# Routing to experts and sending rows to them moved into the state-space stage of a two-layer kernel

## What was changed

- Each expert gets its own region of 8192 slots in `gathered`, so a token's slot needs only the counts so far. `gathered` grows from 272 to 1040 tiles. It is still zeroed in blocks of 8 tiles: 10 blocks at the start (34 before) and four in each of 30 attention batches.
- Routing is done for four tiles (one pair of batches) at a time inside the state-space stage: small operations of DVE, PE and ACT are put between the steps of the scan, for the pair before. The sends of the pair before that stand in POOL's program, eight per batch. The last two pairs are sent after the stage.
- After the stage a short computation finds which tile of which region each of the 272 loop iterations reads, and SP loads that tile's number from SBUF into a register (four at a time) before it issues the read.
- ACT makes 1+e and (1+e)-1, which POOL made. SP's DMA copies x3 into x_tok (POOL's copy before), and another DMA fills the x part of the rows (DVE's copy before). The residual y_mam stays in PSUM (out_ps) instead of SBUF. The transposed x3 of a pair is kept only for that pair.
- Router parameters are loaded at the start of the state-space stage. The experts' weights are still loaded at its end.

```diff
 FT = FF // P
 SLOT_TILES = TILES * TOP + EXPERTS
 OUTSIDE = 2 * TOKENS * TOP
+REGION = TOKENS
+REGION_TILES = REGION // P
+ALL_TILES = EXPERTS * REGION_TILES + EXPERTS
+RT = 4
+ROUTE = 18
...
         yg = carve(HALF, SEQ)
         dbl_s = carve(SEQ)
         reset = carve(SG, 1)
-        y_mam = carve(TPB, D)
         x3 = carve(TPB, D)
+        x3T = [None, carve(SEQ)]
         in_wt = carve(2 * INNER)
+        x3T[0] = in_wt[:, 0:INNER]
         tap_w = carve(TAPS, INNER)
...
             g_v = gathered.rearrange("(n t p) w -> n p t w", t=CLEAR, p=P)
-            for i in range(SLOT_TILES // CLEAR):
+            EACH = 4
+            early = ALL_TILES // CLEAR - EACH * (BATCH - 2)
+            for i in range(early):
                 sp.dma_start(g_v[i], zeros).then_inc(cleared, 16)
 
             with sp.Fori(0, BATCH // 2 - 1) as p:
@@ -467,8 +503,17 @@
                     sp.wait_ge(pj_full, USES * b + PROJ_AT[0] + 1)
                     sp.dma_start(x_in[j], x_v[bass.ds(b + 2, 1)].rearrange("o p t d -> p (o t) d")
                                  ).then_inc(x_loaded[j], 16)
+                    for i in range(EACH):
+                        sp.dma_start(g_v[bass.ds(EACH * b + early + i, 1)].rearrange("o p t w -> p (o t) w"), zeros
+                                     ).then_inc(cleared, 16)
 
             sp.wait_ge(ht_free, 1 + CHUNKS)
+            sp.dma_start(router, t["L1_ffn_rw"]).then_inc(r_loaded, 16)
+            sp.dma_start(keys_t, t["L1_ffn_keys"]).then_inc(r_loaded, 16)
+            sp.dma_start(rb_b, t["L1_ffn_rb"].partition_broadcast(P)).then_inc(r_loaded, 16)
+            r_v = t["router_constants"]
...
+            def store_x3(b):
+                wait_apart(sp, x3_done, TPB * (b + 1))
+                sp.dma_start(x_tok[:, bass.ds(TPB * b, TPB), :], x3).then_inc(x3_stored, 16)
+
+            def fill_x(r):
+
+                if not (isinstance(r, int) and r == 0):
+                    wait_apart(sp, sent, PER_PAIR * r)
+                wait_apart(sp, x3_stored, 16 * (2 * r + 2))
+                sp.dma_start(pay[:, :, 0:D], x_tok[:, bass.ds(RT * r, RT), :]).then_inc(pay_x, 16)
+
+            def mamba_sp(p, has_prev, routes, sends, last):
+                if sends:
+                    fill_x(p - 2)
+                if has_prev:
+                    store_x3(2 * p - 1)
+                broadcast_bc(p, 1, not has_prev)
+                store_x3(2 * p)
+                if not last:
+                    broadcast_bc(p + 1, 0, False)
+
+            broadcast_bc(0, 0, True)
+            mamba_pairs(sp, mamba_sp)
+            fill_x(LAST - 1)
+            store_x3(BATCH - 1)
             sp.wait_ge(x3t_free, BATCH)
...
             slots_v = gathered.rearrange("(n p) w -> n p w", p=P)
-            for j in range(2):
-                sp.wait_ge(sent[j], 16 * TOP * TILES // 2)
+            sp.wait_ge(sent, PER_PAIR * (LAST + 1))
+            sp.wait_ge(slots_known, 1)
 
             def load_slots(p, first, last):
+                row = nc.values_load_multi_w_load_instructions(tile_row[0:1, bass.ds(QUAD * p, QUAD)], engines=[mybir.EngineType.SP],
+                                                               min_val=0, max_val=ALL_TILES - 1,
+                                                               skip_runtime_bounds_check_because="it counts tiles up to the last region")[1]
                 for i in range(QUAD):
                     n = QUAD * p + i
 
                     wait_apart(sp, dest_step, 3 * (n - QUAD + 1))
-                    src = slots_v[n] if first or last else slots_v[bass.ds(n, 1)].rearrange("o p w -> p (o w)")
-                    sp.dma_start(xg[i], src).then_inc(xg_loaded[i], 16)
+                    sp.dma_start(xg[i], slots_v[bass.ds(row[i], 1)].rearrange("o p w -> p (o w)")).then_inc(xg_loaded[i], 16)
             pairs(sp, load_slots, SLOT_TILES // QUAD)
...
-            def batch(b, j, has_prev, has_next, has_second):
+            def find_logits(r):
+
+                pe.wait_ge(x3t_free, 2 * r + 2)
+                for i in range(RT):
+                    last = nc.tensor.matmul(lg_ps[:, i, :], x3T[i // TPB][:, i % TPB * P:(i % TPB + 1) * P], router,
+                                            start=True, stop=True)
+                last.then_inc(lg_full, 1)
+
+            def find_ranks(r):
+
+                pe.wait_ge(route_step, ROUTE * r + 6)
+                nc.tensor.matmul(rank_ps, tri, mask, start=True, stop=False)
+                for i in range(RT - 1):
+                    n = RT - 1 - i
+                    nc.tensor.matmul(rank_ps[:, i + 1:, :], ones_c, mask[:, i:i + 1, :].to_broadcast([P, n, EXPERTS]),
+                                     start=False, stop=False)
+                nc.tensor.matmul(rank_ps, ones_c, mask_sum.unsqueeze(1).to_broadcast([P, RT, EXPERTS]),
+                                 start=False, stop=True).then_inc(rank_full, 1)
+
...
                     in_proj_u(b + 2, 0)
                 sum_states(b, j, 5)
+                if routes:
+                    pe.wait_ge(yg_done, HALF * b + 1)
+                    if j == 0:
+                        find_logits(r)
+                    else:
+                        find_ranks(r)
...
                 nc.scalar.activation(sp_e, sp_e, ACT.Exp, scale=-1.0).then_inc(sp_exp, 1)
+                act.wait_ge(sp_exp, bb + 1)
+                nc.scalar.activation(sp_w, sp_e, ACT.Copy, bias=1.0).then_inc(sp_one, 1)
                 for h in range(HALF):
                     last = nc.scalar.activation(dt_s[j][:, h, :], dt_ps[:, h, :], ACT.Relu, bias=dt_bc[:, h:h + 1])
                 last.then_inc(sp_pos, 1)
+                act.wait_ge(sp_one, bb + 1)
+                nc.scalar.activation(sp_t, sp_w, ACT.Copy, bias=-1.0).then_inc(sp_back, 1)
 
             def softplus_ln(bb):
...
 
-            def store_x3t(b):
+            def store_x3t(b, j, r):
+
                 act.wait_ge(x3t_full, b + 1)
-                nc.scalar.copy(x_feat[:, bass.ds(b * SEQ, SEQ)], x3t_ps[:].rearrange("p a b -> p (a b)")).then_inc(x3t_free, 1)
-
-            def batch(b, j, has_prev, has_next):
+                ge(act, lg_full, r)
+                nc.scalar.copy(x3T[j], x3t_ps[:].rearrange("p a b -> p (a b)")).then_inc(x3t_free, 1)
+
+            def router_exp(r):
+                act.wait_ge(route_step, ROUTE * r + 3)
+                nc.scalar.activation(weight, weight, ACT.Exp).then_inc(rexp_done, 1)
...
             def residual(b):
 
                 dve.wait_ge(out_full, b + 1)
-                nc.vector.scalar_tensor_tensor(y_mam, x_tok[:, bass.ds(TPB * b, TPB), :], 2.0, out_ps,
...
                 dve.wait_ge(k_rstd, b + 1)
                 dve.wait_ge(k_var, TPB * (b + 1))
                 ge(dve, x3t_full, b)
-                ge(dve, x3_stored, b)
+                ge(dve, x3_stored, 16 * b)
                 for i in range(TPB):
-                    nc.vector.tensor_scalar(x3[:, i, :], y_mam[:, i, :], mv[:, i, 0:1], rstd[:, i:i + 1],
+                    nc.vector.tensor_scalar(x3[:, i, :], out_ps[:, i, :], mv[:, i, 0:1], rstd[:, i:i + 1],
                                             ALU.subtract, ALU.mult).then_inc(x3_done, 1)
 
...
+            def biased_logits(r):
+                dve.wait_ge(lg_full, r + 1)
+                nc.vector.tensor_tensor(logits[:, :, 0:EXPERTS], lg_ps, r_bias.unsqueeze(1).to_broadcast([P, RT, EXPERTS]),
+                                        ALU.add).then_inc(route_step, 1)
+
+            def largest(r):
+                wait_apart(dve, route_step, ROUTE * r + 1)
+                for i in range(RT):
+                    last = nc.vector.max(top8[:, i, :], logits[:, i, 0:EXPERTS])
+                last.then_inc(route_step, 1)
+
+            def below_largest(r):
+                dve.wait_ge(route_step, ROUTE * r + 2)
+                nc.vector.tensor_tensor(weight, logits[:, :, 0:EXPERTS], top8[:, :, 0:1].to_broadcast([P, RT, EXPERTS]),
+                                        ALU.subtract).then_inc(route_step, 1)
+                nc.vector.memset(top8[:, :, TOP:], FOUND).then_inc(route_step, 1)
+
+            def take_largest(r):
+                wait_apart(dve, route_step, ROUTE * r + 4)
+                for i in range(RT):
+                    last = nc.vector.match_replace(found[:, i, :], top8[:, i, :], logits[:, i, :], TAKEN)
+                last.then_inc(route_step, 1)
+
+            def find_mask(r):
+                dve.wait_ge(route_step, ROUTE * r + 5)
+                nc.vector.tensor_tensor(mask, found[:, :, 0:EXPERTS], logits[:, :, 0:EXPERTS],
+                                        ALU.not_equal).then_inc(route_step, 1)
+
+            def masked_weight(r):
+                dve.wait_ge(route_step, ROUTE * r + 6)
+                dve.wait_ge(rexp_done, r + 1)
+                nc.vector.tensor_tensor(chosen, mask, weight, ALU.mult).then_inc(route_step, 1)
+
+            def weight_sum(r):
+                dve.wait_ge(route_step, ROUTE * r + 7)
```

(212 more changed lines are left out.)

280 lines of the change are left out of this document (131 added, 149 removed).

## The computation

```python
x = layernorm(x + attention(x))                # 16 heads, causal, with a linear bias
x = layernorm(x + ffn(x))                      # gated, 512 wide, four products
x = layernorm(x + mamba_layer(x))              # below
x = layernorm(x + experts(x))                  # below

def mamba_layer(x):                            # returns x + out_proj(...)
    xc, z = silu(conv(in_proj(h))), ...        # h = layernorm(x) * g + b; 256 inner channels
    dt = softplus(dt_proj(...) + dt_proj_b)    # B, C: 16 states
    state[l] = exp(dt[l] * A) * state[l-1] + (dt[l] * xc[l]) * B[l]    # over 256 positions
    return x + out_proj((sum_s(state * C) + xc * D) * silu(z))

def experts(x):                                # 16 experts, the best 4 of each token
    logits = -sum((x[:, None, :] - keys) ** 2, -1) + x @ rw.T + rb
    topv, topi = top_k(logits, 4)
    w = softmax(topv)
    out_e = gelu(x @ w1[e].T + b1[e]) @ w2[e].T + b2[e]
    return sum_k(w[k] * out_{topi[k]})
```

## Where the time went without the edit

| what | us |
|---|---|
| median of 3 timed runs | 3717.44 (3710.31 to 3719.03) |
| the profiled execution | 3719.28, span 3717.4 |
| PE busy | 2746.6 (74%) |
| DVE busy | 2425.9 (65%) |
| ACT busy | 1873.8 (50%) |
| POOL busy | 1779.3 (48%) |
| indirect DMAs into `gathered`, busy on POOL | 249.0 (256 of them) |

### Profiler output for the unedited kernel

The page is one execution under the profiler, slowest core; times in us unless marked ns, Lnnn a source line. Parts: engine busy times, 40 slices in busy tenths (PEclk is TensorE's granted clock), DMA queues, the critical chain, the costliest instruction groups (busy, mean ns, idle before and its releaser), DMA issues.

```text
span 3717.4 us, 62844 instructions
## 1 busy us (share of the span) xinstructions
PE 2746.6 (74%) x17595; PEld 2173.1 (58%) x17690; DVE 2425.9 (65%) x4820; ACT 1873.8 (50%) x4665; POOL 1779.3 (48%) x1536
## 2 busy tenths in 40 slices
PE   5898898898899999577777777776300049999960
PEld 3566666666688888455555555554300049999960
DVE  2566656666424333499999999998500057777779
ACT  2566656666544444477777777774000025555530
POOL 1111211111235444478888887785177754444431
PEclk8899989999999999799999999998555579999985
DMA  9000000000000000233222333331311112222235
GB/s 277 22 6 4 4 4 6 4 4 3 1 1 0 0 0 0 102 137 136 122 121 122 136 136 136 136 132 67 96 55 53 54 55 63 63 64 63 64 95 166
DMA packets 148002, 252.12 MB, mean 68 GB/s; under 512 B 21056, under 2 KB 117324, under 8 KB 139633
## 3 DMA queue, kind: packets, MB, share of 16 engines
q1 hardware_dynamic: 131056, 216.87, 17.1%
q0 software_dynamic: 16896, 34.64, 2.8%
HBM read 192.66 MB, written 59.83 MB: 68 GB/s over the span
## 4 chain that ended last, share of the span: by engine, by line
DVE 22%; issue 14%; PE 13%; POOL 3%; DVEq 3%; ACT 2%; DMA 0%; POOLq 0%; SPq 0%; ACTq 0%
DVE ps L1387 13%; PE ps L902 5%; PE ps L911 5%; POOL gathered L1858 3%; DVEq L1571 2%; DVE arena L1397 2%; DVE arena L1579 1%; PE ps L814 1%; DVE arena L1428 1%; DVE arena L1645 1%; PE ps L823 1%; ACT ps L1126 1%; PE ps L879 1%; ACT L1117 1%; DVE arena L1650 0%
## 5 line engine op out<-in xcount | busy, mean ns | idle before, releaser
L814 PE MATMUL ps<-arena,cst 128*128 128x256 f32 x2048 | 540.7, 411 | 198.6 <-DVE arena L1397 198.5
L1789 POOL TENSOR_TENSOR arena<-arena 128x1024 f32<-128x1024 f32 x256 | 597.3, 2355 | 95.2 <-DVE ps L1387 87.9
L1181 ACT ACTIVATE arena<-ps,arena 128x128 f32<-128x128 f32 x1088 | 311.1, 369 | 642.3 <-PE ps L902 642.3
L1387 DVE TENSOR_TENSOR_SCAN ps<-ps,arena 128x1024 f32<-128x1024 f32 x256 | 585.7, 2288 | 7.6 <-POOL arena L1789 6.5
L814 PEld LDWEIGHTS ps<-arena,cst 128*128 128x128 f32 x2048 | 394.1, 201 | 329.6 <-DVE arena L1397 275.1
L1126 ACT ACTIVATE ps<-arena 128x255 f32<-128x255 f32 x1024 | 426.2, 462 | 0.8
L1868 POOL DMA_INDIRECT results<-arena x272 | 272.8, 1003 | 311.2 <-DVE arena L1603 186.4
L1685 POOL TENSOR_TENSOR qT<-arena 128x512 fp32r<-128x512 f32 x64 | 81.4, 1272 | 596.0 <-ACT arena L956 596.0
L962 ACT ACTIVATE arena<-ps,arena 128x128 f32<-128x128 f32 (+1 forms) x1024 | 347.4, 430 | 20.9 <-DVE arena L1223 20.9
L894 PE MATMUL ps<-cst,arena 128*128 128x128 f32 x272 | 74.6, 274 | 360.4 <-DMA arena<-gathered 360.4
L902 PE MATMUL ps<-arena 128*128 128x128 f32 x2176 | 294.1, 278 | 43.6 <-DVE arena L1579 38.5
(11 more groups left out here) (202 smaller groups left out, 5455.3 us busy)
## 6 DMA issues: line engine op xcount, KB each, us to landing
arena<-bc_rows SPq DMA_DIRECT2D x64, 2048.0 KB, 9.2
gathered<-arena SPq DMA_DIRECT2D x34, 544.0 KB, 7.7
arena<-gathered SPq DMA_DIRECT2D x272, 68.0 KB, 1.9
arena<-results SPq DMA_DIRECT2D x16, 1024.0 KB, 5.2
results<-arena POOLq DMA_INDIRECT x272
arena<-L_attn_x SPq DMA_DIRECT2D x32, 128.0 KB, 2.1
arena<-L_ffn_w SPq DMA_DIRECT2D x1, 4096.0 KB, 14.3
arena<-L_ffn_w SPq DMA_DIRECT2D x16, 256.0 KB, 5.1
```

The source lines that it names most:

```text
L814: last = nc.tensor.matmul(y_ps[h], ident, hc[q % RING_OUT][:, s, :], start=False, stop=quad == QUADS - 1 and s == SG - 1)
L1181: last_ = nc.scalar.activation(hid[i % 2][:, m, :], h_ps[i % 2][:, m, :], ACT.Gelu, bias=w_t[i][:, 2 * FF + m:2 * FF + m + 1])
L1387: nc.vector.tensor_tensor_scan(dA_ps[q % 2].rearrange("p s l -> p (s l)"), dA_ps[q % 2].rearrange("p s l -> p (s l)"), dBu[q % RING_IN].re ...
L1789: nc.gpsimd.tensor_tensor(dBu[q % RING_IN], b_all[j][:, SG * quad:SG * (quad + 1), :], du_s[:, h, :].unsqueeze(1).to_broadcast([P, SG, SEQ ...
```

## Measured

The edit saved 5.0% of the run time.

The changed kernel took 3532.55 us (median of 4 runs, 3503.52 to 3553.83) against 3717.56 us (3710.31 to 3719.03): ratio 0.9498, 95% interval 0.9466 to 0.9531, so about 185 us or 5% faster. Its profiled execution has a span of 3529.0 us.

| part of the span | before, us | after, us | difference |
|---|---|---|---|
| up to the first scan of the state-space stage | 1553.8 | 1545.3 | -8.5 |
| first to last scan | 1029.5 | 1209.8 | +180.3 |
| last scan to the first product of the expert loop | 431.0 | 74.4 | -356.6 |
| expert loop and last pass | 703.1 | 699.5 | -3.6 |

A forecast was written before the change was run, and what follows sets the result against it. Bounds: routing and sends with nothing useful overlapping behind the state-space stage, and DVE within it, with POOL becoming the limit after the change. 3717 - 350 + 105 - 24 = 3448, plus 12 for SP waits: 3460 us, between 3395 and 3555.

The forecast's parts named there:

- about 350 us: Behind the state-space stage: most of 408 us of routing and sends goes, about 60 us stay, saving about 350 us.
- POOL becomes the limit, 36 us a batch, 105 us given back: State-space stage: sends make POOL the limit at 36 us a batch; 28 batches times 3.7 us give back about 105 us.
- POOL's own sum: State-space stage: POOL's batch is 24.9 us of operations; eight sends at 1.29 us each make it 35.2 us.
- DVE gains 2.5 us of routing a batch and stays near 34 us: State-space stage: DVE gains some 2.5 us of routing a batch, less the normalisation's saving, and stays under POOL, near 34 us.
- The normalisation: DVE in the state-space stage: at 0.84 us an operation, slow for its size, it saves time by reading PSUM.
- ACT takes 1.2 us a batch at 74% busy, which costs nothing: State-space stage: ACT takes on 1.2 us a batch while 74% busy, at no cost in time.
- At the start minus 24 us: Kernel start: zeros no longer hold back an x load, for which PE waited 24.6 us, saving 24 us.
- The expert loop: Expert loop: its register loads hide behind a ring of four tiles.
- 12 us that were forecast for waits behind SP's longer queue: SP's queue: its greater length brings waits that add 12 us to the total.

## Review

### Why the prediction was right in its gain and wrong about the stage

The main cause of the gain: before, 256 indirect DMAs were issued one after the other behind the state-space stage with PE idle. The gap from the last scan to the first product of the expert loop was 431 us; without the sends, in the kernel before, it was 137 us; in the changed kernel it is 74 us. The prediction took about 350 us for this, and the traces show 357.

Half of the 74 us left, 37 us, passes between the first 16 of the last sends and the first product: SP issues the 19 loads of the experts' weights only behind the fill of the last rows, which waits for those sends (2793 to 2824 us). An earlier load was not tried.

The main cause of the loss, 180 us in the state-space stage: small DVE operations that take two inputs from SBUF, or copy within it, stand still while POOL's tensor operations run, and ACT's two new operations made DVE wait. Counted by what each adds to the length of the stage, the 180 us are 86 us in which routing was held, 41 us of its own work, 14 us of its waits for PE, 33 us in which the softplus minimum was held and 45 us of waits for ACT, less 27 us of the normalisation and 12 us of smaller changes. Point by point:

- **"POOL becomes the limit, 36 us a batch, 105 us given back."** This step failed: the stage went from 1030 to 1210 us, and DVE set it. In the changed kernel's stage POOL waited 118 us for DVE, and DVE 9 us for POOL, 6.5 of them at the first scan. With two of the routing tiles in PSUM and the same work on POOL the stage took 1141 us; with all sends taken out of it, POOL waited 160 us for DVE's scans, and the stage still took 1156 us. POOL's own sum was about right: 28 batches at 35.2 us and four at 24.9 are 1085 us, and POOL was busy 1009 us and paused another 52 us ahead of sends. But DVE took longer. So eight sends a batch, priced at 1.29 us each, cost some 0.24 us each, an estimate from one profile with them and one without.
- **"DVE gains 2.5 us of routing a batch and stays near 34 us."** This is the term that was mis-sized; the stage took 37.8 us a batch. Routing's own work was as forecast, 66 us in 30 batches, 2.2 us each, but it was held for more than that. In the changed kernel's stage the products, copies and additions of routing on SBUF have means of 0.44 to 1.74 us, but for one copy behind another (0.16 us), against about 0.2 us where one input lies in PSUM or POOL runs no tensor operation. Taking each group's busy time less its free time (0.16 to 0.21 us an operation), routing was held for 86 us; the softplus minimum, not edited, was held for another 35 us (55.8 us for 31, against 0.68 us each). As a test, 128 extra products of two 128x64 SBUF tiles in the kernel before cost 152 us (1.35 us each): the 96 that began inside a tensor operation of POOL ended 0.08 to 0.09 us after it, the other 32 took 0.21 us. 128 sums over one such tile at the same places cost 10 us (0.21 us each). Putting two of the routing tiles in PSUM took 74 us off the changed kernel.
- **The normalisation.** The prediction saw that 0.84 us was slow for its size and counted what reading PSUM saves; it fell to 0.40 us, 27 us over the stage. It did not ask why it had been slow. Before, 31 of its 64 operations took 1.33 to 1.34 us, and each ended just after a tensor operation of POOL; the others took 0.33 to 0.35 us. This spread in the trace before the change was the sign that DVE is held beside POOL, and it bore on every operation on SBUF that the change added.
- **"ACT takes 1.2 us a batch at 74% busy, which costs nothing."** Wrong. The two operations stood ahead of the decays that the scan of step 4 reads, and DVE's wait for ACT at the scans rose from 1.1 to 46.0 us. With the same operations behind those decays the wait was 6.0 us, the stage 40 us shorter, and the kernel took 3482.7 us, 50 us less. A share of 74% says nothing of who waits at one place in the order.
- **"At the start minus 24 us."** Right in mechanism: PE's wait of 24.6 us for an x load is gone, and the last attention batch is 18 us earlier. But the first scan is only 8.5 us earlier in the profiled runs. Some 5 us went between attention and the gated network, where the granted clock was 0.91 from 900 to 1070 us against 0.97 before, and 3 us into five router loads that now stand ahead of the stage's weights. One profile each does not settle so small a difference: three kernels with the change reached the first scan at 1530, 1545 and 1547 us, three without it at 1554, 1558 and 1559 us, with nearly the same code up to there, which is 16 us in the mean.
- **TensorE's clock**, which the prediction left out: the granted clock of the stage fell from 0.95 to 0.90. DVE's waits for PE in the stage only went from 19 to 26 us, so this cost little directly; what it cost through later operations of ACT was not tested.
- **The expert loop.** Its register loads cost nothing that shows: 703.1 us before, 699.5 after.

The prediction of 3460 us lay 73 us under the measured 3532.55 us, inside its range. The gap is the stage, 75 us more than the 105 that it allowed; the start's missing 15 us are about made up by 12 us that were forecast for waits behind SP's longer queue and did not come, and by a phase that shrank by 7 us more than forecast.

The Trainium skill, page "SBUF — State Buffer", section "Who interferes with whom", says that a DVE instruction with two SBUF inputs contends with a GpSimd instruction that reads SBUF, that SBUF copies in a two-port mode contend too, and that one with at most one SBUF input outside those modes does not. This case agrees: 1.35 us in the mean for the extra products against 0.21 us for the sums at the same places, and 0.21 to 0.23 us for a routing product with one input in PSUM, in all 15 cases, 14 of them inside a tensor operation of POOL. By that rule the operations at risk could have been seen in the code: five operations of routing per pair have two SBUF inputs, and two copies that were held move data within SBUF. The section also says that PE and ACT never wait for this; here ACT only became late through its own order.

### What to carry to other kernels

Before moving small DVE operations beside a busy POOL, count how many SBUF inputs each has: here one with two cost about 1.2 us more than its work, one with an input in PSUM or a reduction of one tile cost its own 0.2 us. Copies within SBUF, and the normalisation's scale and shift within it, were held too, with a single tensor input. An operation that is slow for its size, with a wide spread of its durations, may be held by another engine, as the normalisation was here; price new operations of its kind at its mean and not at their size. An engine at 74% can still be late at one place: put operations behind what another engine waits for, not ahead of it.

### What the runs showed of the hardware

- In the changed kernel a DVE copy of 128x64 within SBUF, which began within 0.01 us of a tensor operation of POOL in the stage each time, took 0.18 us in seven cases and 2.39 to 2.40 us in the other seven, and in the run without sends 2.39 us in the median, nearly a whole POOL tensor operation (2.36 us).
- POOL's indirect DMAs by themselves hardly held such operations: between 1760 and 2400 us of the changed kernel, seven of eight products of mask and weight (two SBUF inputs of 128x64) ran within a send, and took 0.20 to 0.21 us; the eighth met a tensor operation of POOL and took 1.96 us.
- By the profile, a DVE operation that has begun can still be held: in the same stretch eight of the softplus minima (0.68 us where free) started some 0.56 us ahead of a POOL tensor operation and ended 0.56 us behind it, after 3.5 us. POOL's spans are rough, so the order at the start is less sure than the end.
- The changed kernel's four runs spread over 50 us. The four of before beside them spread over 9 us, but thirteen later ones over 25, and ten of the kernel with the extra sums over 38, so part of it is not the change's. Within the changed kernel's one profile, too, a pair of batches with routing and sends took anything from 73 to 81 us, where before the pairs took 63 to 66 us. That the two programs' relative position differs from run to run would fit, but was not tested.
